# Five of 256 gathers of a batch move from GpSimd to SyncE, row by row

## The diff under test

The sixteenth row of five chunks per batch (first tile: heads 0, 2, 4; second tile: heads 4, 6) is no longer gathered by GpSimd. VectorE turns these indices into byte offsets. SyncE writes them to DRAM and reads them back as a line on one partition, loads 16 of them at a time into registers, and issues one transfer of 1 KB per node into one of five slots of their own. ScalarE waits for each half of such a slot and scales it, and TensorE takes it as the eighth row of its part. Each semaphore of the ring counts one gather less in those parts. SyncE's loads and stores of batches are placed between these groups. Two conversions of VectorE now write over their source, which makes room for the slots.

```diff
+    FAR = ((0, 0), (0, 2), (0, 4), (1, 4), (1, 6))
+    FAR_K = K - 1
+    FAR_REGS = 16
+    def near_rows(b, n):
+        return KP if far_of(b, n) is None else KP - 1
-        tf = sb("tf", [P, 2 * H, K])
+        tf = ti[:, :, :].bitcast(f32)
-        fpf = sb("fpf", [P, H, K])
+        fpf = fp[:, :, :].bitcast(f32)
+        far = sb("far", [P, len(FAR), ROW])
# SyncE
+            def far_column(b, t):
+                sp.wait_ge(S["far_ready"], b * T + t + 1)
+                sp.dma_start(far_dram[t][:, :].rearrange("g p -> p g"), far_idx[t][:, :],
+                             allow_slow_non_contiguous=True).then_inc(S["far_out"], 16)
+            def far_row(b, t):
+                sp.wait_ge(S["far_out"], b * 32 + 16 * (t + 1))
+                sp.dma_start(far_line[t], far_dram[t][:, :].rearrange("g p -> (g p)").unsqueeze(0)).then_inc(S["far_in"], 16)
+            def far_rows(b, t, g, beside={}):
+                at = t * NFAR[0] + g
+                line = far_line[t].rearrange("o (g p) -> o g p", g=NFAR[t])
+                if after(b, 0):
+                    sp.wait_ge(S["part_added"], b * (PARTS * CH) + FAR_N[at] + 1 - PARTS * CH)
+                sp.sem_inc(S["far_turn"], 1)
+                for p in range(0, P, FAR_REGS):
+                    for move in beside.get(p // FAR_REGS, ()):
+                        move()
...
+                        sp.load(far_at, line[:, g, p:p + FAR_REGS])
+                        for k in range(FAR_REGS):
+                            v = sp.snap(far_at[k], donate=True, min_val=0, max_val=(H * NKV - 1) * ROW * 4)
+                            sp.dma_start(far[p + k:p + k + 1, at, :].bitcast(mybir.dt.uint8),
+                                         table_bytes[bass.ds(v, ROW * 4)].unsqueeze(0)
+                                         ).then_inc(far_arrived[at][p // (P // 2)], 16)
+            def fetch(b):
+                far_here(b, 0)
+                far_rows(b, 0, 0)
+                if after(b, 0):
+                    load_back(b - 1) if not isinstance(b, int) or b > 1 else None
+                far_rows(b, 0, 1)
+                far_rows(b, 0, 2, {2: [lambda: far_column(b, 1)], 5: [lambda: far_row(b, 1)]})
+                far_here(b, 1)
+                if after(b, 1):
+                    store(b - 2)
+                far_rows(b, 1, 0)
+                if not isinstance(b, int) or b + 2 < NB:
+                    load_front(b + 2)
+                if isinstance(b, int) and b + 1 == NB:
+                    far_rows(b, 1, 1)
+                else:
+                    far_rows(b, 1, 1, {4: [lambda: far_column(b + 1, 0)], 7: [lambda: far_row(b + 1, 0)]})
# GpSimd
-                        for k in range(KP):
+                        for k in range(near_rows(b, n)):
# ScalarE, after the rows of the ring
+                    g = far_of(b, n)
+                    if g is not None:
+                        s = h * K + FAR_K
+                        for half in range(2):
+                            act.wait_ge(far_arrived[g][half], (b + 1) * (16 * P // 2))
+                        last = act.activation(far[:, g, :], far[:, g, :], ACT.Copy,
                                               scale=wgt[p][:, t, s:s + 1])
# TensorE
+                        row = ring[:, n % RING, k, :] if k < near_rows(b, n) else far[:, g, :]
# VectorE, once a tile
+                    ts(far_idx[t][:, :], fidx[:, heads[0]:heads[-1] + 1:heads[1] - heads[0], FAR_K], float(ROW * 4), None,
+                       ALU.mult).then_inc(S["far_ready"], 1)
```

More of the change, by code:

```diff
@@ L47, in build_program @@
     RING = 4
+    FAR = ((0, 0), (0, 2), (0, 4), (1, 4), (1, 6))
+    FAR_K = K - 1
+    NFAR = [sum(t == side for side, h in FAR) for t in range(T)]
+    FAR_REGS = 16
     G = 64
@@ L61, in build_program, with is_last, chunk, far_of @@
     NPOOL = 22
+    def is_last(b):
+        return isinstance(b, int) and b == NB - 1
+    def chunk(b, j):
+        return (j % T, j // T) if is_last(b) else divmod(j, H)
+    def far_of(b, n):
+        place = chunk(b, n // PARTS)
+        return FAR.index(place) if place in FAR and n % PARTS == FAR_K // KP else None
+    def near_rows(b, n):
+        return KP if far_of(b, n) is None else KP - 1
+    def near_before(b, n):
+        return 16 * sum(near_rows(b, m) for m in range(n + 1) if m % RING == n % RING)
+    NEAR = [near_before(0, CH * PARTS - RING + i) for i in range(RING)]
+    FAR_N = [PARTS * (t * H + h) + FAR_K // KP for t, h in FAR]
     ctx = ExitStack()
@@ L160, in build_program @@
         res = sb("res", [P, T, D])
+        far = sb("far", [P, len(FAR), ROW])
+        far_idx = [sb(f"far_idx{t}", [P, NFAR[t]], i32) for t in range(T)]
+        far_line = [rows[16 + t:17 + t, 0:P * NFAR[t]].bitcast(i32) for t in range(T)]
+        far_dram = [nc.dram_tensor(f"far_dram{t}", [NFAR[t], P], i32, kind="Internal").ap() for t in range(T)]
+        table_bytes = tables.rearrange("a b -> (a b)").bitcast(mybir.dt.uint8)
         def place(buf, at, n):
@@ L225, in build_program @@
             f_agg_ps=1, f_x1=1, f_x1n=1, f_x1nT_ps=1, f_x1nT=1, f_qp_ps=4, f_qp=4,
-            f_sim_ps=4, f_sim=4, f_fs=2, f_exp=2, f_weights=2, x1_kept=1,
+            f_sim_ps=4, f_sim=4, f_fs=2, f_exp=2, f_weights=2, x1_kept=1, far_ready=2, far_out=32, far_in=32,
             idx_ready=2, part_scaled=PARTS * CH, part_added=PARTS * CH, chunk_saved=CH,
@@ L241, in build_program @@
         for name in ("w_front", "w_loaded", "s_pool", "s_act", "s_pe", "s_dve_a", "s_dve_w", "dve_step",
-                     "pool_turn", "dve_turn", "pe_turn"):
+                     "pool_turn", "dve_turn", "pe_turn", "far_turn"):
             S[name] = ctx.enter_context(nc.semaphore(name))
+        far_arrived = [[ctx.enter_context(nc.semaphore(f"far_arrived{g}_{half}")) for half in range(2)]
+                       for g in range(len(FAR))]
         arrived = [ctx.enter_context(nc.semaphore(f"arrived{i}")) for i in range(RING)]
         block = ctx.enter_context(nc.Block())
[L247 to L253, removed]
         def after(b, first):
@@ L343, in store @@
                 sp.dma_start(out[b, :, :].rearrange("(t p) d -> p t d", p=P), res[:, :, :]).then_inc(S["stored"], 16)
+            far_groups = []
+            def far_column(b, t):
[5 more added lines that the diff above has]
+                sp.dma_start(far_line[t], far_dram[t][:, :].rearrange("g p -> (g p)").unsqueeze(0)).then_inc(S["far_in"], 16)
@@ new lines, in far_here @@
+            def far_here(b, t):
+                sp.wait_ge(S["far_in"], b * 32 + 16 * (t + 1))
+                sp.sem_inc(S["far_turn"], 1)
[4 more added lines that the diff above has]
+                    sp.wait_ge(S["part_added"], b * (PARTS * CH) + FAR_N[at] + 1 - PARTS * CH)
+                sp.sem_inc(S["far_turn"], 1)
+                for p in range(0, P, FAR_REGS):
+                    for move in beside.get(p // FAR_REGS, ()):
+                        move()
+                    fetched = len(far_groups)
+                    far_groups.append((at, p))
+                    with ExitStack() as regs:
+                        far_at = [regs.enter_context(sp.register(f"far{fetched}_{k}")) for k in range(FAR_REGS)]
+                        sp.load(far_at, line[:, g, p:p + FAR_REGS])
[4 more added lines that the diff above has]
+                                         ).then_inc(far_arrived[at][p // (P // 2)], 16)
@@ L370, in _ @@
             load_back(0)
[L371 to L378, removed]
+            far_column(0, 0)
+            far_row(0, 0)
+            fetch(0)
+            fetch(1)
+            with sp.Fori(2, NB - 2) as i:
+                fetch(i)
+            fetch(NB - 2)
+            fetch(NB - 1)
+            load_back(NB - 1)
+            store(NB - 2)
             store(NB - 1)
@@ L384, in _ @@
             sp.wait_ge(S["pe_turn"], NB)
+            sp.wait_ge(S["far_turn"], NB * (T + len(FAR)))
         @block.gpsimd
@@ L471, in gather @@
                     act.wait_ge(S["f_weights"], b * 2 + (t + 1))
-                    full = 16 * KP
-                    act.wait_ge(arrived[n % RING], b * (CH * PARTS // RING * full) + (n // RING + 1) * full)
-                    for k in range(KP):
+                    act.wait_ge(arrived[n % RING], b * NEAR[n % RING] + near_before(b, n))
+                    for k in range(near_rows(b, n)):
                         s = h * K + part * KP + k
                         last = act.activation(ring[:, n % RING, k, :], ring[:, n % RING, k, :], ACT.Copy,
+                                              scale=wgt[p][:, t, s:s + 1])
+                    g = far_of(b, n)
[4 more added lines that the diff above has]
+                        last = act.activation(far[:, g, :], far[:, g, :], ACT.Copy,
                                               scale=wgt[p][:, t, s:s + 1])
@@ L645, in gather @@
                     pe.wait_ge(S["part_scaled"], b * (PARTS * CH) + (n + 1))
+                    g = far_of(b, n)
```

(8 more changed lines are left out.)

## The computation

```python
kv_scores, indices = _pk(x, Wq_pk, pk_keys)            # top 16 per node and head, softmaxed scores
offsets = jnp.arange(HEADS, dtype=indices.dtype) * NUM_KV
ind = indices + offsets[None, None, :, None]
k = jnp.einsum('bnhk,bnhkd->bnhd', kv_scores, keys_table[ind])
v = jnp.einsum('bnhk,bnhkd->bnhd', kv_scores, values_table[ind])
```

## The kernel as it stood

| | |
|---|---|
| time, median of 3 runs | 10615.07 us (10610.82 to 10621.36) |
| the profiled execution: time, span | 10612.95 us, 10611.2 us |
| GpSimd busy | 7817.2 us (74%) |
| TensorE busy | 7467.5 us (70%) |
| VectorE busy | 5874.7 us (55%) |
| ScalarE busy | 4370.7 us (41%) |
| DMA, mean over the span | 105 GB/s |
| TensorE's granted clock, mean | 0.816 of full speed |
| chain that ended last | GpSimd 66%, issue 23%, TensorE 7%, ScalarE 2% |

### Its profile

One profiled execution on the slowest core, in us unless ns is written; L12 is line 12 of the kernel. 1 busy time (PEld: TensorE's weight loads), 2 busy tenths in 40 slices (PEclk: granted clock), 3 DMA queues, 4 the chain that ended last, 5 costly groups with the idle time before them and its releaser, 6 DMA issues.

```text
span 10611.2 us, 120924 instructions
## 1 busy us (share of the span) xinstructions
PE 7467.5 (70%) x35104; PEld 6097.8 (57%) x35104; DVE 5874.7 (55%) x23054; ACT 4370.7 (41%) x11010; POOL 7817.2 (74%) x8218
## 2 busy tenths in 40 slices
PE   4676767777677767677776777776777777777776
PEld 3465556655555655565655565555656555665554
DVE  5465555565555665555655555655556655556532
ACT  2344444444444444444444444444444444444441
POOL 5777777777777777777777777777777777777771
PEclk7788888888888888888888888788888888888786
DMA  3333333333333333333333333333333333333331
GB/s 102 107 108 105 108 108 107 108 106 107 108 108 108 108 105 108 108 108 108 105 107 108 108 108 108 106 106 108 107 107 108 105 108 109 108 108 106 104 106 30
DMA packets 439243, 1115.81 MB, mean 105 GB/s; under 512 B 139222, under 2 KB 174297, under 8 KB 438490
## 3 DMA queue, kind: packets, MB, share of 16 engines
q0 software_dynamic: 393216, 1074.27, 35.2%
q1 hardware_dynamic: 45274, 32.91, 1.0%
HBM read 1102.45 MB, written 4.19 MB: 104 GB/s over the span
## 4 chain that ended last, share of the span: by engine, by line
POOL 66%; issue 23%; PE 7%; ACT 2%; DVE 1%; DMA 1%; POOLq 0%; ACTq 0%; DVEq 0%
POOL ring L447 66%; PE bank L620 3%; PE wide L620 3%; ACT ring L476 1%; DMA ring<-in_tables,idx 1%; POOLq L443 0%; PE wide L822 0%; PE wide L747 0%; POOLq L444 0%; ACT qp L466 0%; ACT att L466 0%; PE wide L729 0%; DVE sim L1088 0%; DVE fidx L1090 0%; ACT att L541 0%
## 5 line engine op out<-in xcount | busy, mean ns | idle before, releaser
L447 POOL DMA_INDIRECT ring<-in_tables,idx x8192 | 7811.1, 954 | 2594.2 <-issue 2567.7
L620 PE MATMUL bank<-ring,ident 128*128 128x256 f32 x16384 | 4643.9, 448 | 1510.0 <-ACT ring L476 1505.0
L476 ACT ACTIVATE ring<-ring,wgt 128x256 f32<-128x256 f32 x8192 | 3375.3, 495 | 4364.2 <-DMA ring<-in_tables,idx 4334.6
L620 PEld LDWEIGHTS bank<-ring,ident 128*128 128x128 f32 x16384 | 3690.1, 230 | 2360.7 <-ACT ring L476 1599.0
L983 DVE COPY kv<-bank 128x256 f32<-128x256 f32 x512 | 215.8, 423 | 1270.2 <-PE bank L620 1253.6
L466 ACT ACTIVATE att<-wide 128x512 f32<-128x512 f32 (+2 forms) x384 | 231.5, 603 | 1112.1 <-PE wide L620 648.5
L1110 DVE TENSOR_TENSOR att<-wide,causal 128x384 f32<-128x384 f32 x256 | 130.8, 552 | 763.4 <-PE wide L620 759.7
L1088 DVE TENSOR_TENSOR sim<-sim,bank 128x800 f32<-128x800 f32 x512 | 505.2, 987 | 17.7
L1090 DVE TENSOR_REDUCE fidx<-sim 128x16 f32<-128x800 f32 x512 | 504.7, 986 | 17.8
L1085 DVE TENSOR_TENSOR sim<-fpf,bank 128x800 f32<-128x800 f32 x512 | 503.0, 983 | 9.1
L620 PE MATMUL wide<-att,in_s 128*128 128x64 f32 (+1 forms) x2560 | 481.3, 387 | 23.1 <-ACT qT L466 23.1
(11 more groups left out here) (245 smaller groups left out, 8761.8 us busy)
## 6 DMA issues: line engine op xcount, KB each, us to landing
ring<-in_tables,idx POOLq DMA_INDIRECT x8192
adja<-in_adj SPq DMA_DIRECT2D x32, 256.0 KB
adjc<-in_adj SPq DMA_DIRECT2D x32, 256.0 KB
xa<-in_x SPq DMA_DIRECT2D x32, 128.0 KB
out_x<-res SPq DMA_DIRECT2D x32, 128.0 KB
in_s<-in_inT SPq DMA_DIRECT2D x1, 2336.0 KB
fcd_s<-in_fcdT SPq DMA_DIRECT2D x1, 1024.0 KB
hout_s<-in_houtT SPq DMA_DIRECT2D x1, 1024.0 KB
```

What stands on the lines that cost most here:

```text
L447: pool.indirect_dma_start(out=ring[:, n % RING, k, :], out_offset=None, in_=tables, in_offset=bass.IndirectOffsetOnAxis(ap=idx[p][:, t, s: ...
L476: last = act.activation(ring[:, n % RING, k, :], ring[:, n % RING, k, :], ACT.Copy, scale=wgt[p][:, t, s:s + 1])
L620: return pe.matmul(out_, lhsT, rhs, start=start, stop=stop)
```

## Measured

Change in run time: -1.1%.

The changed kernel takes 10497.94 us (median of four runs, 10493.74 to 10503.75) against 10618.22 us for the kernel before in runs on the same chip: a ratio of 0.9889, interval [0.9878, 0.9901], or 120 us less. The profiled execution has a span of 10502.0 us. TensorE's mean granted clock is 0.811 (0.816 before). GpSimd's share of the chain that ended last fell from 66% to 54%, TensorE's rose from 7% to 15%.

The account below looks back on a forecast made before the run. The prediction took GpSimd's gathers to pace the kernel: 10615 us less 200 us for 160 fewer gathers is 10415 us, plus about 15 us for disturbance, 10430 us, with a range from 10400 to 10570 us.

Parts of the forecast that it names:

- GpSimd sets the pace, and 160 gathers fewer are worth 200 us: GpSimd's gather: one starts every 1.25 us; 5 fewer in each of 32 batches take 200 us off the path.
- SyncE can keep up: SyncE's 640 row transfers per batch: 0.29 us each, 186 us, under 325 us even with registers and waits.
- The rival: SyncE's register-addressed transfers: over 0.52 us each; at 0.56 us SyncE sets the pace, 11470 us; chance of slower 0.19.
- The slots are fetched well before their turn: SyncE's row slots: filled well ahead of use, as its old waits are for events a batch ahead; no size given.
- the term that failed: Whole kernel: about 15 us added for disturbance, with slots fetched ahead and DMA delays costing little with four ring slots.
- About 15 us for disturbance, from DMA packets: Gather ring: more DMA packets may delay landings by tenths of a microsecond, costing little; about 15 us added for disturbance.
- the slack: Consumers of gathered rows: ScalarE idles 4334.6 us waiting for them, so what consumes them has slack.

## Looking back

### Why the prediction was right, and which of its terms was too small

**Direction and range.** The forecast was faster, 10430 us, with a range of 10400 to 10570 us; the changed kernel took 10497.94 us, 120 us less than the kernel before beside it. It lies in the range and 68 us above the forecast. Neither of the two losses below was named ahead: the range was wide enough to hold them, and it was not drawn with them in view.

**GpSimd sets the pace, and 160 gathers fewer are worth 200 us: right.** Over the whole gathering of the kernel before, a gather started every (10412.68 - 92.29) / 8191 = 1.26 us, so 160 are worth 201 us. With SyncE's row transfers left out and one part of seven gathers moved to a better place, the kernel took 10415.5 us beside 10627.87 us for the one before, 212 us less: the whole sum, and some 11 us more, about what GpSimd's waits ahead of one part of the batch fell below their old level (from 14.9 to 2.7 us in batches 2 to 30).

**SyncE can keep up: right, at a higher price than forecast.** The prediction took 0.29 us per row from a small static transfer, 186 us per batch, and allowed for more. Its 0.29 us came from two issues at the start of the run, with no register load among them. Measured were 0.40 us per row with the register loads, 256 us of a 318 us batch (0.50 us per row, where the prediction reckoned with 0.51), and SyncE idled 1412.3 us in all before the next indices. The rival, a SyncE that sets the pace at over 0.52 us per row, did not occur. A part of the price is the load of 16 registers (TENSOR_LOAD in the trace), 1.258 us in the median of 90 loads in mid-run, 0.08 us per row. The Trainium skill, "DMA: Bandwidth & Descriptors", section "Latency and other measured facts", puts the floor of a `tensor_load` at about 600 ns; the trace lies above that floor.

**"The slots are fetched well before their turn": wrong for batch 0.** This is one half of the term that failed. The prediction reasoned from the steady state. In batch 0 SyncE gets the first indices when GpSimd does, at 91 us, needs 14 us for their trip through DRAM and some 52 us for 128 rows, while ScalarE needs them in the second of 32 parts. ScalarE waited 42.6, 31.1 and 19.2 us for the first three slots, and GpSimd, its ring full, 53.9 us. With every wait for SyncE's rows taken away (a constant row used in their place) the kernel took 10446.31 us, 51.6 us less; with batch 0 gathered by GpSimd alone 10454.71 us, 43 us less, which is within the spread the same gain less five gathers.

**About 15 us for disturbance, from DMA packets: wrong in size and in kind.** With nobody waiting for the rows, leaving out all 20480 row transfers changed 10446.31 to 10443.18 us, nothing that can be told apart. What disturbed was the ring's lead. The ring is four slots deep, and a slot used to stand for eight gathers, 10 us. Once a batch TensorE runs a projection of 80 matmuls for the batch before, mostly 15.8 us, before it adds the waiting parts. Of the 32 parts of a batch, counted from 0, part 28 needs the slot that this holds up, the one of part 24. With a part of seven among the three in between, GpSimd gets there one gather (1.25 us) sooner and waits: 44.9 us over batches 2 to 30 in place of 14.9. Without the row transfers, and with that short part moved four parts earlier, the gathers per batch unchanged, these waits fell from 44.4 to 2.7 us, and the ratio to the kernel before from 0.9837 to 0.9802. The length of the projection doesn't explain this fall: it took 15.8 us in 22 of 29 batches with the move and in 20 without, and behind each of these the wait fell from 2.2 to 0.12 us on average. The prediction read the slack off ScalarE's 4334.6 us of idle time, which is an average; the waits of GpSimd in the kernel before, 41 of up to 2.8 us, already showed that at times there was none.

**The sum that closes.** 201 us of gathers, less 52 us of waiting for SyncE's rows at the start, less 30 us of longer ring waits, is 119 us; measured were 120 between the medians, 105 to 130 by the interval of the ratio, and 109 between the two profiled executions. So the sum closes to about 10 us, and its nearness to 120 is in part luck. The main cause of the outcome is GpSimd's 160 gathers fewer, worth 201 us. Of the gain that they make possible, 81 us is given back, 52 of it in batch 0 alone, where the forecast set aside 15.

**What stays open.** With the row transfers left out, TensorE's projection ran at the upper clock level (8.4 us) in none of 29 batches with the short parts where the change puts them, in 7 with one of them moved four parts earlier, and in 15 with another moved two parts earlier, to just before part 28. Why, wasn't found out. Nor was it found out why the moved part took these waits to 2.7 us, below the 14.9 us of the kernel before, in which the three parts ahead of part 28 have 24 gathers too. A kernel that has both remedies, GpSimd gathering batch 0 and the short part moved, with SyncE's rows in use, was not measured. In the mid-run case of the changed kernel the clock fell while TensorE was in a row of back-to-back small matmuls (0.33 us for two until 4202.6 us, 0.47 us after), and the projection that began at 4207.63 us ran at a granted clock of 0.50 throughout. The Trainium skill, "TensorE: Matmul & The Clock Gate", section "Part 1: The HAM clock gate (the "warmup" mystery)", names two states of this clock, 1.2 and 2.4 GHz; the windows over two whole projections, at a granted clock of 0.50 (15.8 us) and 1.00 (8.4 us), agree.

### What to carry to other kernels

When work moves from the engine that sets the pace to a helper that is fast enough on average, look at the first round by itself: there the helper has no lead, and its whole latency is exposed (52 us here, a quarter of the 201 us to be had); let the old engine do that round. A ring that counts parts gets shallower when parts get smaller, so put the smaller parts where no long turn of the consumer falls between a slot's filling and its reuse. Before charging a loss to DMA traffic, look for where the waits stand: here, after the first batch, nearly all that counted stood ahead of one part of 32.

### What the runs showed of the hardware that was not expected

- Some 20480 transfers of 1 KB, each with its address in a register, cost SyncE 0.40 us apiece with the register loads, and cost the gathers of GpSimd beside them nothing that could be told from the spread of the runs (38.1% of the DMA engines' time for the gathers' packets with them and without).
- That share was 35.2% in the kernel before, for more gathers:

```profile
q0 software_dynamic: 393216, 1074.27, 35.2%
```

Per gather it is 0.352 x 10611.2 / 8192 = 0.456 us before and 0.381 x 10442.6 / 8032 = 0.495 us without SyncE's rows, 9% more. Since it doesn't depend on the rows, it has another cause, which wasn't looked into. No run shows whether it cost time.
- The same 80 matmuls took 8.43 us at a granted clock of 1.00 and 15.81 us at 0.50, and of 29 batches the upper level held for a whole projection in 0, 7 or 15, in kernels that differ by the place of one short part.
